# Graph stage of a graph and mixture-of-experts kernel: transposes woven between products, mask by ScalarE's sign

### Which function is being tuned?

```python
def _L0_gnn_ref(cur, incidence_m):            # cur 4096 x 256, incidence_m 4096 x 4096
    mask = incidence_m > 0
    head = mask.astype(incidence_m.dtype)
    head = head / jnp.maximum(jnp.sqrt(jnp.sum(head * head, axis=-1, keepdims=True)), EPS)
    inc = incidence_m + head
    edge_fea = inc @ cur
    edge_degree = jnp.sum(inc, axis=-1, keepdims=True)
    return edge_fea / edge_degree
...
x = x + _L0_gnn_ref(_layernorm(x), adj)
x = x + _L0_ffn_ref(_layernorm(x)[None], ...)[0]   # 8 experts, the best 2 for each token
```

### What does the change do?

TensorE: the eight transposes of the group two ahead are issued one by one in front of the eight pairs of products, and their two waits come before the products. ScalarE: the mask is now `Sign(2^60 * adj - 2^-90)`, read from adj itself, with the sum of the signs (+1 or -1) taken on the way; stored as uint8 it is 1 or 0; GpSimd and VectorE make no masks any more. The count is (sum of signs + 4096) / 2: a constant fifth column of `cnt4` holds 4096, and the square root scales by 0.5. The order of ScalarE's and VectorE's work moves about a group ahead.

```diff
-        mask = sb("mask", [P, 2, N], BF16, st2)
+        mask = sb("mask", [P, 2, N], U8, st2)
...
-        cnt4 = sb("cnt4", [P, 2, GROUPS], F32, st2)
+        cnt4 = sb("cnt4", [P, 2, GROUPS + 1], F32, st2)
...
-            def mask_of(t, u, g):
-                wait_apart(pool, inc_ready, (t - 2) * GROUPS + g + 1)
-                if g == 0:
-                    wait_apart(pool, adj_loaded[u % 4], (t // 4 + 1) * 16 if is_static(t) else (t - u % 4) * 4 + 16)
-                nc.gpsimd.tensor_scalar(mask[:, u % 2, g * GW:(g + 1) * GW], adj_t[:, u % 4, g * GW:(g + 1) * GW],
-                                        LEAST, 0.0, ALU.min, ALU.max).then_inc(mask_ready_pool, 1)
...
             def step(t, u, i):
                 epilogue(t, u)
-                for g in range(GROUPS):
-                    if not is_static(t) or t + 3 < NT:
-                        mask_of(t + 3, u + 3, g)
-                    if g == 1 and (not is_static(t) or t >= 1):
-                        low(t - 1, u - 1)
+                if not is_static(t) or t >= 1:
+                    low(t - 1, u - 1)
...
-            for g in range(GROUPS):
-                mask_of(2, 2, g)
...
             def count(t, u, g):
-                wait_mask(act, t, g)
-                m = mask[:, u % 2, g * GW:(g + 1) * GW]
-                nc.scalar.activation(m, m, ACT.Copy, scale=1.0 / LEAST, accum_out=cnt4[:, u % 2, g:g + 1]).then_inc(count_ready, 1)
+                if g == 0:
+                    act.wait_ge(adj_loaded[u % 4], (t // 4 + 1) * 16 if is_static(t) else (t - u % 4) * 4 + 16)
+                if not is_static(t) or t >= 2:
+                    act.wait_ge(inc_ready, (t - 2) * GROUPS + g + 1)
+                cols = slice(g * GW, (g + 1) * GW)
+                nc.scalar.activation(mask[:, u % 2, cols], adj_t[:, u % 4, cols], ACT.Sign, bias=mask_bias[:, 0:1], scale=MASK_SCALE,
+                                     accum_out=cnt4[:, u % 2, g:g + 1]).then_inc(count_ready, 1)
...
             def sqrt_count(t, u):
                 act.wait_ge(cnt_ready, t + 1)
-                nc.scalar.activation(root[:, u % 2:u % 2 + 1], cnt[:, u % 2:u % 2 + 1], ACT.Sqrt, bias=eps_head[:, 0:1]
+                nc.scalar.activation(root[:, u % 2:u % 2 + 1], cnt[:, u % 2:u % 2 + 1], ACT.Sqrt, bias=eps_head[:, 0:1], scale=0.5
                                      ).then_inc(root_ready, 1)
...
             ln_apply(3)
+            split_hi(0, 0, 0)
...
                 for g in range(GROUPS):
-                    split_hi(t, u, g)
+                    if g + 1 < GROUPS:
+                        split_hi(t, u, g + 1)
+                    elif ahead(1):
+                        split_hi(t + 1, u + 1, 0)
...
-                    if start and g == 2:
+                    if start and g == 0:
                         for q in range(GROUPS):
                             count(1, 1, q)
+                    if g == 0 and ahead(1):
+                        sqrt_count(t + 1, u + 1)
                     if g == 0 and behind(1):
                         add_half(t - 1, u - 1)
-                        if ahead(1):
-                            count(t + 1, u + 1, GROUPS - 1)
-                    if g >= 1 and ahead(2) and not start:
-                        count(t + 2, u, g - 1)
-                    if start and g == 3:
-                        for q in range(GROUPS - 1):
-                            count(2, 2, q)
+                    if ahead(2) and not start:
+                        count(t + 2, u + 2, g)
+                    if start and g >= 2:
+                        for q in range(2):
+                            count(2, 2, 2 * g - 4 + q)
                     if g == 1 and behind(2):
                         high(t - 2, u - 2)
-                    if g == 2 and ahead(1):
-                        sqrt_count(t + 1, u + 1)
                     if g == 2 and behind(1):
                         root_variance(t - 1, u - 1)
...
+            nc.vector.memset(mask_bias[:], MASK_BIAS).then_inc(eps_set, 1)
+            nc.vector.memset(cnt4[:, :, GROUPS:GROUPS + 1], float(N)).then_inc(eps_set, 1)
...
-            def mask_of(t, u, g):
-                if g == 0:
-                    dve.wait_ge(adj_loaded[u % 4], (t // 4 + 1) * 16 if is_static(t) else (t - u % 4) * 4 + 16)
-                nc.vector.tensor_scalar(mask[:, u % 2, g * GW:(g + 1) * GW], adj_t[:, u % 4, g * GW:(g + 1) * GW],
-                                        LEAST, 0.0, ALU.min, ALU.max).then_inc(mask_ready, 1)
...
-            for g in range(GROUPS):
-                mask_of(0, 0, g)
             ln_stats(2)
...
             incidence(0, 0, 0)
             ln_norm(3)
             incidence(0, 0, 1)
+            ln_stats(4)
+            incidence(0, 0, 2)
+            split_lo(0, 0, 0)
...
+
+                def next_lo(g):
+                    if g + 1 < GROUPS:
+                        split_lo(t, u, g + 1)
+                    elif ahead(1):
+                        split_lo(t + 1, u + 1, 0)
+
...
                     if start:
+                        if g == 0:
+                            ln_stats(5)
+                            next_lo(g)
+                            incidence(0, 0, 3)
+                            ln_norm(4)
+                            ln_norm(5)
+                            head_scale(1, 1)
+                        if g == 1:
+                            ln_stats(6)
+                            ln_stats(7)
+                            next_lo(g)
+                            head_scale2(1, 1)
+                            ln_norm(6)
+                            ln_norm(7)
+                            incidence(1, 1, 0)
                         if g == 2:
-                            degree(t, u)
-                            head_scale(1, 1)
+                            next_lo(g)
+                            degree(0, 0)
+                            incidence(1, 1, 1)
                         if g == 3:
-                            head_scale2(1, 1)
-                            degree2(t, u)
-                            incidence(1, 1, 0)
-                            incidence(1, 1, 1)
+                            next_lo(g)
+                            degree2(0, 0)
+                            incidence(1, 1, 2)
                         continue
+                    if g == 0 and ahead(1):
+                        head_scale(t + 1, u + 1)
+                    next_lo(g)
                     if g == 0:
                         if u == 3 or (u == 1 and (not is_static(i) or i >= 1)):
                             scale_weights(i if u == 3 else i - 1, 0 if u == 3 else 1, 1)
-                        incidence(t, u, 2)
+                        incidence(t, u, 3)
+                        if ahead(1):
+                            head_scale2(t + 1, u + 1)
                         if behind(3):
                             router(t - 3)
                     if g == 1:
                         residual(t - 1, u - 1)
-                        incidence(t, u, 3)
+                        if ahead(1):
+                            incidence(t + 1, u + 1, 0)
                         row_stats(t - 1, u - 1)
                         dve.wait_ge(x2_stats, t)
-                        if ahead(1):
-                            head_scale(t + 1, u + 1)
+                        degree(t, u)
                         moments(t - 1)
                     if g == 2:
                         if ahead(1):
-                            head_scale2(t + 1, u + 1)
-                        degree(t, u)
-                        if ahead(1):
-                            incidence(t + 1, u + 1, 0)
+                            incidence(t + 1, u + 1, 1)
                         degree2(t, u)
                         norm_scale(t - 1)
                         if u == 2:
@@ -1212,7 +1212,7 @@
                         if u % 2 == 0:
                             scale_weights(i if u == 2 else i - 1, 0 if u == 2 else 1, 0)
                         if ahead(1):
-                            incidence(t + 1, u + 1, 1)
+                            incidence(t + 1, u + 1, 2)
                         normalise(t - 1, u - 1)
...
-            def transposes(t, u, g):
+            def transposes_wait(t, g):
                 wait(pe, inc_ready, t * GROUPS + g + 1)
                 wait(pe, lo_ready, t * GROUPS + g - 1)
+
+            def transpose(u, g, j):
+                return nc.tensor.transpose(tr_ps[:, g % 2, j * P:(j + 1) * P],
+                                           adj_t[:, u % 4, (g * GJ + j) * P:(g * GJ + j + 1) * P], ident[:])
+
+            def transposes(t, u, g):
+                transposes_wait(t, g)
                 for j in range(GJ):
-                    m = nc.tensor.transpose(tr_ps[:, g % 2, j * P:(j + 1) * P],
-                                            adj_t[:, u % 4, (g * GJ + j) * P:(g * GJ + j + 1) * P], ident[:])
+                    m = transpose(u, g, j)
                 m.then_inc(transposed, 1)
...
```

(48 more changed lines are left out.)

### Where does the old version spend its time?

One profiled execution on the slowest core, in us unless ns is written; L12 is line 12 of the kernel. 1 busy time (PEld: TensorE's weight loads), 2 busy tenths in 40 slices (PEclk: granted clock), 3 DMA queues, 4 the chain that ended last, 5 costly groups with the idle time before them and its releaser, 6 DMA issues.

```text
span 1008.0 us, 23376 instructions
## 1 busy us (share of the span) xinstructions
PE 914.4 (91%) x7205; PEld 820.3 (81%) x7206; DVE 670.1 (66%) x1214; ACT 613.7 (61%) x1057; POOL 532.2 (53%) x461
## 2 busy tenths in 40 slices
PE   0689999999999999999996259999999999999994
PEld 0579999899999999999996148888898898898883
DVE  6967888888988888888888934344344444444431
ACT  5677777776777767777655125554554565565450
POOL 3444576555665656756545023555555555465553
PEclk9889999999999999999998559999999999999997
DMA  6745756557665566565435737333233233233322
GB/s 218 289 174 195 280 203 255 186 211 270 222 241 203 197 261 252 221 220 189 165 111 200 269 140 264 74 49 53 42 53 53 42 49 52 48 47 53 49 37 31
DMA packets 56522, 155.44 MB, mean 154 GB/s; under 512 B 9696, under 2 KB 43808, under 8 KB 48160
## 3 DMA queue, kind: packets, MB, share of 16 engines
q1 hardware_dynamic: 32944, 127.28, 34.1%
q0 software_dynamic: 13824, 19.18, 12.1%
q10 hardware_dynamic: 9712, 8.44, 2.5%
HBM read 119.88 MB, written 35.00 MB: 154 GB/s over the span
## 4 chain that ended last, share of the span: by engine, by line
PE 86%; DVE 7%; issue 2%; ACT 2%; DMA 2%; POOL 0%; SPq 0%; POOLq 0%; DVEq 0%; ACTq 0%
PE acc_ps L1264 22%; PE h_ps L505 19%; PE y_ps L520 18%; PE acc_ps L1269 12%; PE tr_ps L1249 11%; PE xt_ps L490 2%; PE lg_ps L1293 1%; DMA adj_tiles<-in_adj_dram 1%; DVE lane_hot L413 1%; DVE adj_tiles L1064 1%; PE ep_ps L1284 1%; ACT mask L859 1%; DVE half_val L410 1%; DVE half_hot L406 1%; PE ep_ps L1300 1%
## 5 line engine op out<-in xcount | busy, mean ns | idle before, releaser
L1264 PE MATMUL acc_ps<-cur,inc_hi 128*128 128x512 f32 x1024 | 371.5, 400 | 2.6 <-DVE inc_lo L1079 2.6
L1269 PE MATMUL acc_ps<-cur,inc_lo 128*128 128x256 f32 x1024 | 292.0, 290 | 5.3 <-DVE inc_lo L1079 5.3
L551 ACT ACTIVATE h_f<-h_ps,b_scaled,relu_scale 128x256 f32<-128x256 f32 x288 | 142.3, 558 | 184.5 <-PE h_ps L505 184.5
L1264 PEld LDWEIGHTS acc_ps<-cur,inc_hi 128*128 128x128 f32 x1024 | 194.5, 190 | 40.9 <-DVE inc_lo L1079 3.0
L1064 DVE SCALAR_TENSOR_TENSOR adj_tiles<-mask,rinv,adj_tiles 128x1024 f32<-128x1024 bf16 x128 | 204.5, 1598 | 0.0
L1269 PEld LDWEIGHTS acc_ps<-cur,inc_lo 128*128 128x128 f32 x1024 | 195.6, 191 | 7.1 <-DVE inc_lo L1079 5.8
L1079 DVE TENSOR_TENSOR inc_lo<-tr_ps,inc_hi 128x1024 fp32r<-128x1024 f32 x128 | 156.0, 1219 | 65.5 <-ACT inc_hi L870 65.3
L505 PE MATMUL h_ps<-x_t,w_resident 128*128 128x256 f16 x1728 | 196.7, 274 | 1.9 <-DVE x_t L589 1.0
L520 PE MATMUL y_ps<-w_resident,h_hl 128*128 x1728 | 194.4, 273 | 0.0
L603 DVE TENSOR_TENSOR h_hl<-h_f,h_hl 128x1024 f16<-128x1024 f32 x72 | 88.2, 1225 | 156.8 <-ACT h_hl L558 156.8
L505 PEld LDWEIGHTS h_ps<-x_t,w_resident 128*128 x1728 | 170.0, 98 | 23.0 <-issue 2.3
(11 more groups left out here) (137 smaller groups left out, 693.4 us busy)
## 6 DMA issues: line engine op xcount, KB each, us to landing
adj_tiles<-in_adj_dram SPq DMA_DIRECT2D x32, 2048.0 KB, 7.7
w_in<-in_L_ffn_w_dram SPq DMA_DIRECT2D x16, 1024.0 KB, 8.0
split_weights<-w_parts SPq DMA_DIRECT2D x16, 1024.0 KB, 5.9
w_resident<-split_weights SPq DMA_DIRECT2D x8, 2048.0 KB, 9.0
x_in<-in_x_dram SPq DMA_DIRECT2D x8, 512.0 KB, 5.3
x_res<-in_x_dram SPq DMA_DIRECT2D x32, 128.0 KB, 7.5
out_dram<-x ACTq DMA_DIRECT2D x32, 128.0 KB, 1.7
expert_inputs<-xhl ACTq DMA_DIRECT2D x32, 128.0 KB, 1.8
```

The costliest lines, as they stand in the source:

```text
L551: nc.scalar.activation(h_f[:, f, :], h_ps[:, f, :], ACT.Relu, bias=b1s[:, bass.ds(e, 1), f], scale=ch[:, bass.ds(e, 1)]).then_inc(relu_rea ...
L1264: return nc.tensor.matmul(acc, inc_hi[:, g % 2, j * P:(j + 1) * P], cur[:, jc, :, :].rearrange("p h d -> p (h d)"), start=(jc == 0), stop= ...
L1269: return nc.tensor.matmul(acc[:, 0:D], inc_lo[:, g % 2, j * P:(j + 1) * P], cur[:, jc, 0, :], start=False, stop=False)
```

### How long did it take before?

| | |
|---|---|
| Median of 3 runs | 1009.74 us (1007.8 to 1011.22) |
| Profiled execution: own time, span | 1009.86 us, 1008.0 us |
| TensorE (PE) busy, whole span | 914.4 us (91%) |
| VectorE (DVE), ScalarE (ACT), GpSimd (POOL) busy | 670.1, 613.7, 532.2 us |
| 25 to 50 us: PE, DVE busy | 15.12, 23.02 us |
| 100 to 500 us, each 100 us: PE busy | 100.00 us, granted clock 1.00 |
| the same, DVE / ACT / POOL busy | 87.2 to 88.2 / 73.1 to 75.9 / 57.6 to 63.6 us |
| 560 to 1008 us (experts): PE busy | 405.64 of 448 us, granted clock 0.94 |
| `inc_hi` (L870), mean of 128 | 1.015 us |
| `inc_lo` (L1079), mean of 128 | 1.219 us |
| GpSimd's mask (L795), mean of 120 | 1.047 us |
| ScalarE's scaling of the mask (L859), mean of 128 | 1.049 us |

### What did the forecast say?

The prediction took the graph stage to be bound by TensorE's instruction stream. From 1009.7 us it added 9 us for late groups and took off 5 us at the start, weaving zero: about 1014 us, range 992 to 1028.

### Faster or slower?

Slower: a run takes 2.6% more time than it did.

| | before | after |
|---|---|---|
| Median | 1010.02 us (4 runs) | 1036.51 us (1035.93 to 1036.85, 4 runs) |
| Ratio, 95% interval | | 1.0262 (1.0246 to 1.0279) |
| Span of the profiled execution | 1008.0 us | 1034.4 us |
| 300 to 400 us: PE / DVE / ACT / POOL busy | 100.00 / 88.21 / 74.87 / 59.66 us | 97.69 / 77.02 / 73.64 / 25.97 us |
| Mean time of a tile, from the router products in 100 to 500 us | 15.55 us | 16.38 us |

A forecast was written before the change was run, and what follows sets the result against it.

The forecast's parts named there:

- Weaving brings nothing on TensorE: TensorE, transposes between products: weaving removes no instruction, the 0.109 us of a transpose stays as stream, so the term is zero.
- The path through ScalarE and VectorE, from the end of one group to the start of the one after next: Products g-2 to g: high part, low part, incidence, hand-overs take 3.6 to 3.95 us, against TensorE's 3.67 us of work.
- The weight scaling costs 9 us: VectorE, two groups in eight: 0.74 us of scaling ahead of the incidence makes them 0.3 to 0.4 us late; 9 us counted.
- most groups fit: Steady part: without masks GpSimd disturbs less, so most groups' path fits within TensorE's 3.67 us plus up to 0.34 us epilogue.
- The start gains 5 us: Tile 0: VectorE's four masks (5.24 us) ahead of the counts go, ScalarE's sign does both at once; 5 us gained.
- The strongest way to the other side: TensorE: woven transpose's slot falls to a bare load's 0.085 us, giving back 25 us, about 989 us; chance of faster 0.32.

### Why the prediction of 1014 us was wrong

The main cause of the 26.5 us: TensorE now waits, at the start of a group of products, for the incidence of the group two ahead. VectorE begins that only after ScalarE's high part (`inc_hi`), its own low part (`inc_lo`) and whatever stands behind them in its order. With the incidence alone moved ahead of the low parts, all else as changed, the kernel took 1012.08 us instead of 1036.51 us: 24.4 of the 26.5 us.

- Weaving brings nothing on TensorE: right. The forecast took the 0.109 us of a transpose as its own stream. It takes 0.11 us between products too. With the same eight transposes as a block in the same place the kernel took 1036.92 us, so weaving costs nothing; with weaving kept and the waits gone a tile took 15.60 us, against 15.55 us before, so it gains nothing.
- The path through ScalarE and VectorE, from the end of one group to the start of the one after next, becomes the limit: right, and its bare length nearly. The forecast said 3.6 us with hand-overs; measured from high part to incidence it is 3.48 us, and 3.70 us with the two hand-overs that the chain shows (0.08 and 0.14 us). With residual and weight scaling both moved out from between low part and incidence, all else as changed, a tile took 15.57 us, against 15.55 us before.
- The weight scaling costs 9 us: right. Moving it from between low part and incidence to ahead of the low part, the residual already out of the way, took the kernel from 1021.92 to 1012.38 us, 9.5 us.
- The failed step: the forecast counted late groups only where a weight scaling precedes the incidence ("most groups fit"). It left out the residual, 0.48 us, which stands there in one group of every tile. From high part to incidence that group takes 4.29 us, not 3.48 us: the residual adds about 0.4 us, and the incidence lasts 1.70 us instead of 1.28 us, as GpSimd has begun an operation shortly before it. With the residual alone behind the incidence the kernel took 1021.92 us: 14.6 us, the largest single part, or 0.46 us a tile. Both parts of the 0.8 us go with that one move, as the incidence then begins ahead of GpSimd's operation and takes 1.28 us.
- The start gains 5 us: failed. Taking over the mask by sign alone, in the old order, did bring 3.6 us (1006.43 us against 1010.01 us). In the changed order tile 0 ended 0.2 us later than before. The third group of products already needs an incidence of tile 1, and TensorE stood for 10.9 us, until 52.5 us. The forecast looked at the work taken off VectorE, not at what the new distance asks for in tile 0. No run moves VectorE's or ScalarE's work within tile 0, so why it waits is read from the trace; but in all six kernels with the lead of two groups ScalarE's `part` of tile 0 began at 63.3 to 64.1 us, with the sign in the old order at 60.06 us.
- Sum: 1014 us forecast, plus 14.6 us for the residual and 5.2 us for the start (5 expected, 0.2 lost), makes 1033.8 us. Of the other 2.7 us some 0.5 us are the scaling (9.5 for 9). The kernel with residual and scaling both moved away is still 2.4 us above the one before (1012.38 against 1010.02 us), and 0.2 us of that is the start's, counted already: about 2.2 us are left. By its trace 1.4 us come in tiles 1 to 29 and some 0.5 us behind them; their cause stays open.
- The strongest way to the other side, a slot of 0.085 us for the woven transpose and 989 us in all, didn't come: the slot stayed at 0.11 us.

Not settled: the best kernels that keep the two groups' lead (1012.1 us with the incidence ahead of the low parts, 1012.4 us with residual and scaling moved away) are still some 6 us behind the sign alone in the old order (1006.4 us). 3.6 to 3.8 us of it is the gain of the start that tile 0 loses, and about 1.5 to 1.6 us come in tiles 1 to 29 (15.57 and 15.60 us a tile against 15.55 us); no run says why.

### What carries over to other kernels?

Moving a consumer one group earlier moves its producer's deadline as well: write down the whole loop from the end of one group, through each engine in its own program order, to the start of the group that waits for it, and include every small operation that stands in between, not just the large ones. Where that loop is as long as the bound engine's own work, put the operation with the new deadline where its engine already idles (here VectorE waited 1.1 us for ScalarE), and ask whom each moved operation feeds: the scaling behind the incidence shortened one path, but ScalarE then waited 2.1 us for the scaled weights and began its next high part 1.1 us late. A new order that takes nothing off the bound engine's stream (weaving here) brings nothing to set against such a wait.

### What did the runs show of the hardware?

VectorE's incidence (both inputs in SBUF) and GpSimd's elementwise work hold each other up. With nothing running on GpSimd, or with GpSimd beginning after it, the incidence takes 1.27 to 1.28 us in the kernel before (39 cases from 100 to 500 us). Where GpSimd was already in an operation it took 1.83 us on average (64 cases, up to 3.25 us; in the longest, that operation had under 0.1 us left and GpSimd's next followed 0.04 us after the incidence's start). In the kernel with the incidence ahead of the low parts it took 3.06 to 3.08 us in 13 cases, each with about 2 us left of a GpSimd operation of 2.15 us. When the residual's move let the incidence start 0.3 us before GpSimd's `xhl`, the incidence fell from 1.70 to 1.28 us and `xhl` grew from 0.68 to 1.48 us. VectorE and GpSimd in that kernel (two timelines):

```profile
306.07 1.28 DVE L1050 SCALAR_TENSOR_TENSOR adj_tiles<-mask,rinv,adj_tiles 128x1024 f32<-128x1024 uint8 x1
```

```profile
306.41 1.48 POOL L797 TENSOR_TENSOR xhl<-xn,xhl 128x256 f16<-128x256 f32 x1 [3.83 <-ACT xhl L881]
```

The Trainium skill (SBUF — State Buffer, section SBUF: two separate sides) says that a VectorE operation with two SBUF inputs and a GpSimd operation that reads SBUF share a pair of ports under an exclusive lock, and that the one that starts first has it for its whole length. The traces agree that the second waits, with 1.70 us against 1.28 us. They differ at the end of the first, as the profile draws it: with up to 0.20 us left of GpSimd's operation the incidence still took 1.28 us in the changed kernel (13 cases), and with 0.61 and 1.98 us left it grew by 0.42 and 1.79 us, each time 0.19 us less than was left.

In the changed kernel the first transpose after a wait is charged 0.32 to 0.33 us, not 0.11 us, after waits of only 0.13 to 0.27 us (48 waits from 110 to 500 us). That comes on top of each wait and is counted as busy, so TensorE's busy share understates what the waits cost: 97.7% busy from 300 to 400 us, while a tile takes 16.38 us instead of 15.55 us, 5.3% more.
